# A preset output and an accumulating store in the last stage of an attention and FFN kernel

## The chip, the cores and the metric

The kernel runs on all eight cores of one Trainium2 chip, one batch entry of x on each core, without communication between them. The metric is device time in microseconds of the slowest core. A profile comes from one execution; its rows are those of the slowest core, core 3 here.

## The reference

For each of 8 batch entries x (2048 tokens by 1024 features, float32):

```
xn = (x - mean(x)) / sqrt(var(x) + 1e-5)            # per token
q, k, v = xn @ Wq.T, xn @ Wk.T, xn @ Wv.T           # 16 heads of 64
s = softmax((q @ k.T) / 8 * pmask) @ v              # pmask: 1, or sigmoid(w) between groups of tokens
W1q, W2q = ternary(W1), ternary(W2)                 # clip(round(W / (mean|W| + 1e-5)), -1, 1)
g = silu(relu(xn @ W1q.T + b1) @ W2q.T + b2)        # 1024 -> 4096 -> 1024
out = x + s * g
```

## The kernel before, in words

Everything stays transposed: features on the 128 partitions, tokens along the free dimension, cut into blocks of 512 tokens (`TS` is 4) and of 128 features (`DC` is 8). The FFN's 4096 hidden features are worked in four quarters (`NQ`). A quarter is 32 units ("F1", quarter, block of hidden features, block of tokens) that make `h`, and 32 units ("F2", quarter, output block `dc`, token block `ts`) that multiply `h` by the quarter's part of W2. A unit is eight matmuls of 128 by 128 by 512 into one PSUM bank (`eight`, line 338). The list `FFN` holds the 256 units in order; `F_OF` is a unit's place in it.

`build_slots` deals the units out: the first 177 go, with the projections, into free slots of the attention loop; the last 79, `TAIL`, run behind attention. `TAIL` begins in F2 of the third quarter; then come F1 and F2 of the last quarter, in this trace from about 844 and from 899 us. In `TAIL` the units take the eight PSUM banks in turn (`BANK`), and TensorE waits before a unit until the bank's last user was read out (`wait_out_of_psum`). `ON_ACT` lists the units that ScalarE reads out: F1 in `TAIL` (Relu, line 596) and the 32 units of the last F2, `LASTF2`. All other units VectorE reads out in `out_of_psum`: for F2 of quarter 0 it writes the partial sum `y` (bf16, with b2), for quarters 1 and 2 it adds the bank to `y` (line 679).

In the last F2 TensorE first multiplies an identity by the block of `y` (line 394) into the bank, and the eight products are added to it, so the bank holds the finished sum. ScalarE applies SiLU to the bank (line 605) into `gb` (two buffers) and issues the stores of `outT` (`send`, line 588), three blocks later. VectorE runs `product(n)`, the gated attention `s_of` times `gb` into `cb` (line 747, three buffers), and `result(n - 1)`, `cb` plus the block of x in `xr`, into `ot` (line 755, eight buffers; it waits until the store of eight blocks ago has landed). GpSimd (POOL) loads the blocks of x into `xr` (line 329): eight when attention is done, the next when F1 is done.

The ternary weights: SP loads a 128 by 1024 block into one of three buffers `stg` (line 305; it waits on `v_qz`, the count of quantised blocks), VectorE makes it ternary in two instructions (`quantise`, lines 697 and 702) into one of four buffers `wz`. The second waits until TensorE has finished the four units that used the buffer. Block n serves units 4n to 4n + 3. `quant_after(f)` says which block VectorE quantises after unit f: two blocks ahead, once in four units. `STAGE` is SP's order of loads, made from it; the loads of `gam`, over which the mean of |W| is taken, come earlier in the same list.

Each engine's program is written out by hand in the order in which it runs, and engines meet only in semaphores.

Of the kernel before, what the change touches and what calls it, by code (L numbers as in the profile page):

```python
# [17 lines left out]
DC = D // 128  # L18
# [17 lines left out]
RR = 24  # L36
# [44 lines left out]
ON_ACT = {u for u in TAIL if u[0] == "F1"} | set(LASTF2)  # L81
# [15 lines left out]
def quant_after(f):  # L97

    return f // 4 + 2 if f % 4 == 1 and f // 4 + 2 < NQZ else None
# [24 lines left out]
def build_nc():  # L124
# [45 lines left out]
    o_xr = o_att + 2048 * (ER + 4)  # L170
    xr = [at(o_xr + 2048 * i if i < 8 else o_xn + 2048 * (i - 8), 512, F32) for i in range(RR)]
    assert o_xr + 2048 * 8 <= o
    ot = [at(o_att + 2048 * i, 512, F32) for i in range(ER)]
    cb = [at(o_att + 2048 * (ER + i), 512, F32) for i in range(3)]
    gb = [at(o_att + 2048 * (ER + 3) + 1024 * i, 512, BF16) for i in range(2)]
    assert o_att + 2048 * (ER + 4) <= o
# [80 lines left out]
    d_xr = [sem(f"d_xr{i}") for i in range(RR)]  # L257
# [5 lines left out]
    a_exp, a_ln, a_rc, a_u = sem("a_exp"), sem("a_ln"), sem("a_rc"), sem("a_u")  # L263

# [4 lines left out]
    v_cb, v_o = sem("v_cb"), sem("v_o")  # L269
# [11 lines left out]
    def sync_program(e):  # L281
# [11 lines left out]
        for kind, i in STAGE:  # L293
# [6 lines left out]
            else:  # L300
                qi, j = i // 16, i % 16
                row = (qi * 8 + j % 8) * 128
                if i >= SR:
                    e.wait_ge(v_qz, i - SR + 1)
                e.dma_start(out=stg[i % SR][:], in_=(w1d if j < 8 else w2d)[row:row + 128, :]
                            ).then_inc(d_stg[i % SR], 16)


    def gpsimd_program(e):
# [12 lines left out]
        e.wait_ge(v_s, NITP)  # L322
        for i, u in enumerate(LASTF2):
            dc, ts = u[2], u[3]
            if i == ER:
                e.wait_ge(p_u, U_OF[("F1", NQ - 1, FCQ - 1, TS - 1)] + 1)
            if i >= RR:
                e.wait_ge(v_o, i - RR + 1)
            e.dma_start(out=xr[i % RR][:], in_=xT[dc * 128:(dc + 1) * 128, ts * 512:(ts + 1) * 512]
                        ).then_inc(d_xr[i % RR], 16)  # L330


    def tensor_program(e):
        def eight(out, stationary, moving, strips, first=True):

            for c in range(8):
                if not strips:
                    mm = e.matmul(out, stationary[:, c * 128:(c + 1) * 128], moving[c],  # L338
                                  start=(first and c == 0), stop=(c == 7))
                    continue  # L340
                for q in range(4):
                    mm = e.matmul(out[32 * q:32 * q + 32, :],  # L342
                                  stationary[:, c * 128 + 32 * q:c * 128 + 32 * q + 32], moving[c],
                                  start=(first and c == 0), stop=(c == 7), tile_position=(0, 32 * q))
            mm.then_inc(p_u, 1)

        def unit(u):
# [30 lines left out]
            elif u[0] == "F1":  # L378
                n = F_OF[u] // 4
                ts = u[3]  # L380
                if ts == 0:
                    e.wait_ge(v_qz, n + 1)
                eight(out, wz[n % QR], [xn[:, c * T + ts * 512:c * T + (ts + 1) * 512] for c in range(DC)], strips)
            else:
                n = F_OF[u] // 4
                qi, dc, ts = u[1], u[2], u[3]
                last = qi == NQ - 1
                if ts == 0:
                    e.wait_ge(v_qz, n + 1)
# [127 lines left out]
    def scalar_program(e):  # L517
# [67 lines left out]
        def send(n):  # L585
            dc, ts = LASTF2[n][2], LASTF2[n][3]
            e.wait_ge(v_o, n + 1)
            e.dma_start(out=outT[dc * 128:(dc + 1) * 128, ts * 512:(ts + 1) * 512],
                        in_=ot[n % ER][:]).then_inc(d_out[n % ER], 16)

        e.wait_ge(d_b1, 16)
        for u in TAIL:
# [5 lines left out]
            elif u in ON_ACT:  # L598
# [261 lines left out]
```

## Time and profile before

| what | us |
|---|---|
| median of 3 runs (lowest, highest) | 971.28 (969.71, 991.17) |
| span of the profiled execution, core 3 | 967.3 |
| spans of the eight cores | 965.1 to 967.3 |
| time of the profiled execution outside its span | not listed |
| TensorE busy in the span | 930.9 |
| VectorE busy | 758.8 |
| ScalarE busy | 627.5 |
| GpSimd busy | 27.4 |

The span goes from the first to the last instruction of a core. Busy times add the instructions of one engine; matmuls overlap in the pipeline, so their busy means are longer than their distance from start to start. "Idle before" is the time an engine stood before an instruction, with what ended it. DMA share is the mean busy share of the core's 16 DMA engines.

### The profile page before, as it was taken

To read this page: it belongs to the slowest core of one execution; us is meant where nothing else is said; L and a number is where in the kernel's file an instruction comes from. 1 tells how busy PE (TensorE), PEld (TensorE's weight loads), DVE (VectorE), ACT (ScalarE), POOL (GpSimd) and SP (SyncE) were. 2 spreads that over 40 slices of the span, in tenths; PEclk is the share of its full clock that TensorE was granted. 3 is DMA by queue.
4 is the path that set the end of the run, shared out by engine and by line. 5 is a ranking of instruction groups with operands and counts; after the bars stand their busy time and mean duration, and the time that the engine had idled before them with its cause. 6 is when DMAs were issued, how large, how long until landed. Compare 5 with 4: busy or idle time off the path is not lost.

```text
span 967.3 us, 32593 instructions; the slowest of 8 cores (965.1 to 967.3 us)
## 1 busy us (share of the span) xinstructions
PE 930.9 (96%) x12524; PEld 380.1 (39%) x12524; DVE 758.8 (78%) x1095; ACT 627.5 (65%) x739; POOL 27.4 (3%) x54
## 2 busy tenths in 40 slices
PE   2899999999999999999999999999999999999997
PEld 1443333333333333333333333333333333444443
DVE  3858879997788888888888888888788888732568
ACT  2566776777777777777777777777777775033322
POOL 0000000000000000000000000000000000100500
PEclk9999999999999999999999999999999999999999
DMA  8588696663110111121112110201110111631785
GB/s 211 145 228 258 238 297 207 228 222 113 35 45 26 44 47 46 45 46 45 28 43 46 46 46 25 62 30 46 35 46 25 45 46 46 170 114 66 207 286 183
DMA packets 30710, 100.71 MB, mean 104 GB/s; under 512 B 3680, under 2 KB 3680, under 8 KB 30304
## 3 DMA queue, kind: packets, MB, share of 16 engines
q1 hardware_dynamic: 20800, 75.56, 24.7%
q0 software_dynamic: 5152, 14.68, 7.4%
q10 hardware_dynamic: 4608, 8.39, 2.4%
q8 instruction: 104, 1.70, 0.7%
q14 instruction: 46, 0.38, 0.2%
HBM read 96.52 MB, written 8.39 MB: 108 GB/s over the span
## 4 chain that ended last, share of the span: by engine, by line
PE 86%; DVE 5%; DMA 4%; issue 3%; ACT 1%; DVEq 0%; SPq 0%; ACTq 0%
PE PS L342 41%; PE PS L472 14%; PE PS L456 13%; PE PS L338 11%; PE PS L371 3%; PE PS L490 2%; DMA arena<-xP 2%; DMA outT<-arena 2%; PE PS L413 2%; DVE arena L747 1%; ACT arena L560 1%; PE PS L404 1%; DVE arena L718 1%; DVE arena L683 0%; DVE arena L707 0%
## 5 line engine op out<-in xcount | busy, mean ns | idle before, releaser
L560 ACT ACTIVATE arena<-PS 128x1024 bf16<-128x1024 f32 x512 | 496.0, 1021 | 195.5 <-PE PS L456 195.5
L342 PE MATMUL PS<-arena 128*32 128x512 bf16 x7552 | 448.6, 379 | 1.1 <-DVE arena L667 1.1
L342 PEld LDWEIGHTS PS<-arena 128*32 128x32 bf16 x7552 | 203.2, 97 | 204.1 <-issue 1.8
L456 PE MATMUL PS<-arena 64*128 64x512 bf16 x1024 | 155.7, 381 | 2.8 <-ACT arena L560 2.6
L472 PE MATMUL PS<-arena 128*32 128x512 bf16 x2048 | 157.6, 384 | 0.3 <-DVE arena L707 0.3
L338 PE MATMUL PS<-arena 128*128 128x512 bf16 x672 | 151.2, 379 | 0.0
L713 DVE TENSOR_TENSOR arena<-arena 128x1024 bf16<-128x1024 bf16 x200 | 136.3, 681 | 0.4 <-ACT arena L560 0.4
L702 DVE SCALAR_TENSOR_TENSOR arena<-arena 128x1024 bf16<-128x1024 f32 x64 | 82.2, 1284 | 34.4 <-PE PS L338 24.8
L338 PEld LDWEIGHTS PS<-arena 128*128 128x128 bf16 x672 | 65.6, 98 | 79.3 <-issue 0.7
L667 DVE TENSOR_SCALAR arena<-PS,arena 128x512 bf16<-128x512 f32 x96 | 71.5, 746 | 17.6 <-PE PS L342 16.8
L718 DVE TENSOR_TENSOR arena<-arena 128x1024 bf16<-128x1024 bf16 x100 | 69.0, 690 | 7.8
L472 PEld LDWEIGHTS PS<-arena 128*32 128x32 bf16 x2048 | 31.6, 94 | 107.7 <-issue 107.3
L456 PEld LDWEIGHTS PS<-arena 64*128 64x128 bf16 x1024 | 29.9, 94 | 112.0 <-issue 111.6
L683 DVE TENSOR_REDUCE arena<-arena 128x1 f32<-128x2048 f32 x32 | 72.8, 2275 | 0.0
L596 ACT ACTIVATE arena<-PS,arena 128x512 bf16<-128x512 f32 x32 | 22.0, 687 | 51.9 <-PE PS L338 51.9
L679 DVE TENSOR_TENSOR arena<-arena,PS 128x512 bf16<-128x512 bf16 x64 | 43.6, 683 | 14.9 <-PE PS L342 10.1
L652 DVE TENSOR_SCALAR arena<-PS,arena 128x512 bf16<-128x512 f32 x32 | 24.0, 749 | 36.7 <-PE PS L342 36.1
L697 DVE TENSOR_SCALAR arena<-arena 128x1024 bf16<-128x1024 f32 x64 | 47.9, 748 | 0.8
L490 PE MATMUL PS<-arena 128*32 128x512 bf16 x424 | 41.4, 380 | 5.1 <-DVE arena L718 4.5
L605 ACT ACTIVATE arena<-PS 128x512 bf16<-128x512 f32 x32 | 19.1, 597 | 40.7 <-DVE arena L747 23.2
L571 ACT ACTIVATE arena<-arena 32x512 bf16<-32x512 f32 x64 | 39.7, 621 | 1.0
L413 PE MATMUL PS<-arena 128*128 128x512 bf16 x128 | 32.0, 396 | 4.7 <-DMA arena<-wvb 4.7
(51 smaller groups left out, 447.3 us busy)
## 6 DMA issues: line engine op xcount, KB each, us to landing
arena<-w1b SPq DMA_DIRECT2D x16, 1024.0 KB, 7.2
arena<-w1b SPq DMA_DIRECT2D x32, 512.0 KB, 3.7
arena<-w2b SPq DMA_DIRECT2D x16, 1024.0 KB, 7.4
arena<-w2b SPq DMA_DIRECT2D x32, 512.0 KB, 3.5
arena<-xP SPq DMA_DIRECT2D x16, 512.0 KB, 4.9
arena<-xT POOLq DMA_DIRECT2D x32, 256.0 KB, 10.0
outT<-arena ACTq DMA_DIRECT2D x32, 256.0 KB, 4.1
arena<-wvb POOLq DMA_DIRECT2D x2, 1024.0 KB, 14.8
```

The costliest lines, as they stand in the source:

```text
L338: mm = e.matmul(out, stationary[:, c * 128:(c + 1) * 128], moving[c], start=(first and c == 0), stop=(c == 7))
L342: mm = e.matmul(out[32 * q:32 * q + 32, :], stationary[:, c * 128 + 32 * q:c * 128 + 32 * q + 32], moving[c], start=(first and c == 0), st ...
L413: mm = e.matmul(bank(2 + tc % 2), xn[:, c * T + tc * 128:c * T + (tc + 1) * 128], wv[0][:, c * 512:(c + 1) * 512], start=(c == 0), stop=(c ...
L456: mm = e.matmul(bank(b + hh), kb[hp % 2][rows, kc * 128:(kc + 1) * 128], rhs, start=True, stop=True, tile_position=(64 * hh, 0))
L472: mm = e.matmul(bank(4)[32 * q:32 * q + 32, :], vt[:, col:col + 32], pt[gi % PR][:, 512 * (q // 2):512 * (q // 2) + 512], start=(kc == 0), ...
L490: mm = e.matmul(bank(5)[32 * q:32 * q + 32, :], ones32[:], two[q // 2][:, 512 * (q % 2):512 * (q % 2) + 512], start=first, stop=last, tile ...
L560: e.activation(out=pt[gi % PR][:], in_=PS[:, b:b + 1024], func=AF.Exp, scale=0.125, bias=-4.0).then_inc(a_exp, 1)
L667: e.tensor_scalar(out=h[:, fc * T + ts * 512:fc * T + (ts + 1) * 512], in0=src, scalar1=b1r[:, qi * FCQ + fc:qi * FCQ + fc + 1], scalar2=0 ...
L683: e.tensor_reduce(out=gred[:, i:i + 1], in_=gam[i % GR][:], axis=AX.X, op=ALU.add, apply_absolute_value=True).then_inc(v_gam, 1)
L702: e.scalar_tensor_tensor(out=wz[n % QR][:], in0=stg[n % SR][:], scalar=thr[k][:, 0:1], in1=lt[:], op0=ALU.is_gt, op1=ALU.subtract).then_in ...
L713: e.tensor_tensor(out=tt[g % TR][:], in0=pt[(2 * g) % PR][:], in1=pt[(2 * g + 1) % PR][:], op=ALU.add).then_inc(v_t, 1)
L718: e.tensor_tensor(out=tt[g % TR][:], in0=tt[g % TR][:], in1=tt[(g + 1) % TR][:], op=ALU.add).then_inc(v_f, 1)
```

## The change

The output is no longer x plus a product computed on chip and stored. SP copies x into `outT` from DRAM to DRAM, eight copies of 1 MB, one after every third staging load from number 11 to 32, and the last step adds s * g to it with a DMA that accumulates: GpSimd issues one for each of the 32 blocks (256 KB), from `cb`, which is now eight buffers deep; `product(n)` waits until the accumulate of eight blocks ago has landed. The loads of x, `result`, `ot`, `xr` and `send` are gone.

The identity products are gone. VectorE adds bank and `y` into `pre` (float32, three buffers), ScalarE applies SiLU to `pre`, and VectorE makes `product` one block later. ScalarE no longer reads those banks.

The last eight weight blocks (56 to 63) get buffers of their own, `wl`, and are quantised after every fourth unit of F1 of the last quarter, between the usual ones; `QZ_AT` is a block's place in the new order, and SP's loads and TensorE's waits go by it. The diff, cut to its core:

```diff
-ON_ACT = {u for u in TAIL if u[0] == "F1"} | set(LASTF2)
+ON_ACT = {u for u in TAIL if u[0] == "F1"}
...
-    return f // 4 + 2 if f % 4 == 1 and f // 4 + 2 < NQZ else None
+    n = f // 4
+    if f % 4 == 1 and n + 2 < NQZ - DC:
+        return n + 2
+    if f % 4 == 3 and NQZ - 2 * DC <= n < NQZ - DC:
+        return n + DC
+    return None
...
+QZ_AT = {n: k for k, n in enumerate(n for kind, n in STAGE if kind == "qz")}
...
+    cb = [at(o_att + 2048 * i, 512, F32) for i in range(ER)]
+    pre = [at(o_att + 2048 * (ER + i), 512, F32) for i in range(3)]
     gb = [at(o_att + 2048 * (ER + 3) + 1024 * i, 512, BF16) for i in range(2)]
-    assert o_att + 2048 * (ER + 4) <= o
+    wl = [at(o_att + 2048 * (ER + 4 + i), 1024, BF16) for i in range(DC)]
+    assert o_att + 2048 * (ER + 4 + DC) <= o
+
+    def wz_of(n):
+        return wl[n - (NQZ - DC)] if n >= NQZ - DC else wz[n % QR]
...
+                k = QZ_AT[i]
+                if k >= SR:
+                    e.wait_ge(v_qz, k - SR + 1)
+                e.dma_start(out=stg[k % SR][:], in_=(w1d if j < 8 else w2d)[row:row + 128, :]
+                            ).then_inc(d_stg[k % SR], 16)
+                if i % 3 == 2 and i // 3 - 3 in range(DC):
+                    dc = i // 3 - 3
+                    e.dma_start(out=outT[dc * 128:(dc + 1) * 128, :], in_=xT[dc * 128:(dc + 1) * 128, :]
+                                ).then_inc(d_cp, 16)
...
-        e.wait_ge(v_s, NITP)
-        for i, u in enumerate(LASTF2):
+        e.wait_ge(d_cp, 16 * DC)
+        for n, u in enumerate(LASTF2):
             dc, ts = u[2], u[3]
-            if i == ER:
-                e.wait_ge(p_u, U_OF[("F1", NQ - 1, FCQ - 1, TS - 1)] + 1)
-            if i >= RR:
-                e.wait_ge(v_o, i - RR + 1)
-            e.dma_start(out=xr[i % RR][:], in_=xT[dc * 128:(dc + 1) * 128, ts * 512:(ts + 1) * 512]
-                        ).then_inc(d_xr[i % RR], 16)
+            e.wait_ge(v_cb, n + 1)
+            e.dma_start(out=outT[dc * 128:(dc + 1) * 128, ts * 512:(ts + 1) * 512], in_=cb[n % ER][:],
+                        accum_op=ALU.add).then_inc(d_out[n % ER], 16)
+        for i in range(ER):
+            e.wait_ge(d_out[i], 16 * (len(LASTF2) // ER))
...
                 n = F_OF[u] // 4
                 qi, dc, ts = u[1], u[2], u[3]
-                last = qi == NQ - 1
                 if ts == 0:
-                    e.wait_ge(v_qz, n + 1)
+                    e.wait_ge(v_qz, QZ_AT[n] + 1)
                 if dc == 0:
                     wait_out_of_psum(e, [("F1", qi, fc, ts) for fc in range(FCQ)])
-                if last:
-                    wait_out_of_psum(e, [("F2", qi - 1, dc, ts)])
-                    e.matmul(out, ident[:], y[:, dc * T + ts * 512:dc * T + (ts + 1) * 512],
-                             start=True, stop=False)
-                eight(out, wz[n % QR], [h[:, c * T + ts * 512:c * T + (ts + 1) * 512] for c in range(FCQ)], strips,
-                      first=not last)
+                eight(out, wz_of(n), [h[:, c * T + ts * 512:c * T + (ts + 1) * 512] for c in range(FCQ)], strips)
...
-            elif u in ON_ACT:
+            elif u in LASTF2:
                 n = LASTF2.index(u)
-                e.wait_ge(p_u, U_OF[u] + 1)
+                e.wait_ge(v_u, EV_AT[u])
                 if n >= 2:
                     e.wait_ge(v_cb, n - 1)
                 else:
                     e.wait_ge(v_s, NITP)
-                e.activation(out=gb[n % 2][:], in_=bank(BANK[U_OF[u]]), func=AF.Silu).then_inc(a_u, 1)
-                if n >= 3:
-                    send(n - 3)
-        for n in range(len(LASTF2) - 3, len(LASTF2)):
-            send(n)
-        for i in range(ER):
-            e.wait_ge(d_out[i], 16 * (len(LASTF2) // ER))
+                e.activation(out=gb[n % 2][:], in_=pre[n % 3][:], func=AF.Silu).then_inc(a_g, 1)
...
+                elif qi == NQ - 1:
+                    n = LASTF2.index(u)
+                    e.wait_ge(v_u, EV_AT[("F2", qi - 1, dc, ts)])
+                    if n == 0:
+                        e.wait_ge(v_s, NITP)
+                    if n >= 3:
+                        e.wait_ge(a_g, n - 2)
+                    e.tensor_tensor(out=pre[n % 3][:], in0=yt, in1=src, op=ALU.add).then_inc(v_u, 1)
...
-            k = n // 8 % 2
+            k, i = n // 8 % 2, QZ_AT[n]
             e.wait_ge(v_thr, k + 1)
-            e.wait_ge(d_stg[n % SR], 16 * (n // SR + 1))
-            if n >= 1:
-                e.wait_ge(v_qz, n)
-            e.tensor_single_scalar(out=lt[:], in_=stg[n % SR][:], scalar=thrn[k][:, 0:1],
+            e.wait_ge(d_stg[i % SR], 16 * (i // SR + 1))
+            if i >= 1:
+                e.wait_ge(v_qz, i)
+            e.tensor_single_scalar(out=lt[:], in_=stg[i % SR][:], scalar=thrn[k][:, 0:1],
                                    op=ALU.is_lt).then_inc(v_lt, 1)
-            e.wait_ge(v_lt, n + 1)
-            if n >= QR:
+            e.wait_ge(v_lt, i + 1)
+            if QR <= n < NQZ - DC:
                 e.wait_ge(p_u, U_OF[FFN[4 * (n - QR) + 3]] + 1)
-            e.scalar_tensor_tensor(out=wz[n % QR][:], in0=stg[n % SR][:], scalar=thr[k][:, 0:1], in1=lt[:],
+            e.scalar_tensor_tensor(out=wz_of(n)[:], in0=stg[i % SR][:], scalar=thr[k][:, 0:1], in1=lt[:],
                                    op0=ALU.is_gt, op1=ALU.subtract).then_inc(v_qz, 1)
...
         def product(n):
             dc, ts = LASTF2[n][2], LASTF2[n][3]
-            e.wait_ge(a_u, EV_AT[LASTF2[n]])
-            if n == 0:
-                e.wait_ge(v_s, NITP)
-            if n >= 3:
-                e.wait_ge(v_o, n - 2)
-            e.tensor_tensor(out=cb[n % 3][:], in0=gb[n % 2][:], in1=s_of[dc][:, ts * 512:(ts + 1) * 512],
-                            op=ALU.mult).then_inc(v_cb, 1)
-
-        def result(n):
-            e.wait_ge(d_xr[n % RR], 16 * (n // RR + 1))
+            e.wait_ge(a_g, n + 1)
             if n >= ER:
                 e.wait_ge(d_out[n % ER], 16 * (n // ER))
-            e.wait_ge(v_cb, n + 1)
-            e.tensor_tensor(out=ot[n % ER][:], in0=cb[n % 3][:], in1=xr[n % RR][:], op=ALU.add).then_inc(v_o, 1)
+            e.tensor_tensor(out=cb[n % ER][:], in0=gb[n % 2][:], in1=s_of[dc][:, ts * 512:(ts + 1) * 512],
+                            op=ALU.mult).then_inc(v_cb, 1)
...
-            elif u[0] == "F2":
-                n = LASTF2.index(u)
-                product(n)
-                if n >= 1:
-                    result(n - 1)
+            if u in LASTF2 and LASTF2.index(u) >= 1:
+                product(LASTF2.index(u) - 1)
             if quant_after(F_OF[u]) is not None:
                 quantise(quant_after(F_OF[u]))
-        result(len(LASTF2) - 1)
+        product(len(LASTF2) - 1)
```

## Rows read from the trace of the kernel before

**Rows 1.** The page, part 1: busy time of the engines, share of the span, instructions.
```profile
PE 930.9 (96%) x12524; PEld 380.1 (39%) x12524; DVE 758.8 (78%) x1095; ACT 627.5 (65%) x739; POOL 27.4 (3%) x54
```
**Rows 2.** Table by stage: stretch, its length, busy engines (instructions), TensorE clock, DMA share, GB/s.
```profile
500.00:520.00 20.00, 20.00 (x320) 7.97 (x316) 15.67 (x27) 15.44 (x18) 0.53 (x1) 1.00 0.17 40
845.00:899.00 54.00, 54.00 (x252) 24.47 (x250) 16.24 (x17) 21.30 (x31) 0.00 (x0) 1.00 0.28 88
899.00:925.00 26.00, 26.00 (x122) 11.81 (x121) 18.33 (x26) 9.31 (x15) 13.17 (x24) 1.00 0.90 255
925.00:937.00 12.00, 12.00 (x57) 5.43 (x56) 5.38 (x9) 2.21 (x4) 0.00 (x0) 1.00 0.91 314
```
**Rows 3.** TensorE's timeline in the last F2: start, duration, instructions.
```profile
899.26 0.38 PE L394 MATMUL PS<-arena 128*128 128x512 bf16 x1
899.47 1.89 PE L338 MATMUL PS<-arena 128*128 128x512 bf16 x8
901.20 0.38 PE L394 MATMUL PS<-arena 128*128 128x512 bf16 x1
...
959.98 1.89 PE L338 MATMUL PS<-arena 128*128 128x512 bf16 x8
```
**Rows 4.** Groups by line, 899.2 to 962: busy, mean ns, idle before and releaser.
```profile
L747 DVE TENSOR_TENSOR arena<-arena 128x512 f32<-128x512 bf16 x31 | 21.2, 686 | 17.9 <-ACT arena L605 17.9
L755 DVE TENSOR_TENSOR arena<-arena 128x512 f32<-128x512 f32 x29 | 19.9, 686 | 7.7 <-DMA outT<-arena 7.7
L605 ACT ACTIVATE arena<-PS 128x512 bf16<-128x512 f32 x31 | 18.5, 597 | 39.4 <-DVE arena L747 23.2 <-PE PS L338 16.1
L697 DVE TENSOR_SCALAR arena<-arena 128x1024 bf16<-128x1024 f32 x6 | 4.5, 747 | 0.0
```
**Rows 5.** Timeline of the end, behind TensorE's last matmul.
```profile
962.02 0.60 ACT L605 ACTIVATE arena<-PS 128x512 bf16<-128x512 f32 x1 [1.35 <-PE PS L338]
962.09 3.01 ACTq L588 DMA_DIRECT2D outT<-arena  x4
962.79 0.69 DVE L747 TENSOR_TENSOR arena<-arena 128x512 f32<-128x512 bf16 x1
963.40 1.28 DVE L755 TENSOR_TENSOR arena<-arena 128x512 f32<-128x512 f32 x2
```
**Rows 6.** Timeline of VectorE's adds from PSUM in F2 of the third quarter.
```profile
831.03 1.91 DVE L679 TENSOR_TENSOR arena<-arena,PS 128x512 bf16<-128x512 bf16 x3
...
833.98 0.69 DVE L679 TENSOR_TENSOR arena<-arena,PS 128x512 bf16<-128x512 bf16 x1 [1.04 <-PE PS L338]
```
**Rows 7.** The page, part 5: ScalarE's exponent from SBUF to SBUF.
```profile
L571 ACT ACTIVATE arena<-arena 32x512 bf16<-32x512 f32 x64 | 39.7, 621 | 1.0
```
**Rows 8.** Timeline of VectorE in the last F2: a quantisation and the instruction behind it.
```profile
905.38 0.75 DVE L697 TENSOR_SCALAR arena<-arena 128x1024 bf16<-128x1024 f32 x1
...
906.29 1.28 DVE L702 SCALAR_TENSOR_TENSOR arena<-arena 128x1024 bf16<-128x1024 f32 x1 [0.17 <-DVE arena L697]
...
907.50 0.68 DVE L747 TENSOR_TENSOR arena<-arena 128x512 f32<-128x512 bf16 x1
```
**Rows 9.** The page, part 6: SP's staging loads, KB each, median us to landing.
```profile
arena<-w2b SPq DMA_DIRECT2D x32, 512.0 KB, 3.5
```
**Rows 10.** DMA of 831 to 845, 899 to 935, 943 to 967.3: packets, MB, share.
```profile
q0 software_dynamic: 640, 2.10, 61.3%
...
DMA packets 3476, 9.80 MB, mean 272 GB/s; under 512 B 536, under 2 KB 536, under 8 KB 3473
...
q10 hardware_dynamic: 2458, 4.46, 51.7%
```
**Rows 11.** Waits of SP's queue: us in total, times, longest.
```profile
SPq L304 <- DVE arena L702: 687.4, 55, 23.1
```
**Rows 12.** Timeline of POOL: the loads of x issued when F1 is done.
```profile
899.98 9.95 POOL L329 DMA_DIRECT2D arena<-xT  x18 [63.94 <-PE PS L338]
```
**Rows 13.** DMAs of lines 329 and 588, least, median and longest time to landing.
```profile
DMA to landing us min/median/max: 3.2/10.0/25.2
...
DMA to landing us min/median/max: 2.1/4.1/20.2
```

More of the change, by code:

```diff
@@ L35 @@
 ER = 8
-RR = 24
 PRE = [("K", 0, 0), ("Q", 0), ("K", 0, 1), ("K", 0, 2), ("K", 0, 3)]
@@ L168, in build_nc @@
     o += 5120
[L170 to L174, printed above, removed]
+    cb = [at(o_att + 2048 * i, 512, F32) for i in range(ER)]
+    pre = [at(o_att + 2048 * (ER + i), 512, F32) for i in range(3)]
     gb = [at(o_att + 2048 * (ER + 3) + 1024 * i, 512, BF16) for i in range(2)]
-    assert o_att + 2048 * (ER + 4) <= o
+    wl = [at(o_att + 2048 * (ER + 4 + i), 1024, BF16) for i in range(DC)]
+    assert o_att + 2048 * (ER + 4 + DC) <= o
+    def wz_of(n):
+        return wl[n - (NQZ - DC)] if n >= NQZ - DC else wz[n % QR]
     o_y = o
@@ L256, in build_nc @@
     d_stg = [sem(f"d_stg{i}") for i in range(SR)]
-    d_xr = [sem(f"d_xr{i}") for i in range(RR)]
+    d_cp = sem("d_cp")
     d_out = [sem(f"d_out{i}") for i in range(ER)]
@@ L263, in build_nc @@
     a_exp, a_ln, a_rc, a_u = sem("a_exp"), sem("a_ln"), sem("a_rc"), sem("a_u")
+    a_g = sem("a_g")
     v_c, v_sg, v_st, v_mv, v_xh = sem("v_c"), sem("v_sg"), sem("v_st"), sem("v_mv"), sem("v_xh")
@@ L268, in build_nc @@
     v_gam, v_gs, v_thr, v_lt, v_qz = sem("v_gam"), sem("v_gs"), sem("v_thr"), sem("v_lt"), sem("v_qz")
-    v_cb, v_o = sem("v_cb"), sem("v_o")
+    v_cb = sem("v_cb")
     def wait_out_of_psum(e, units):
@@ L302, in sync_program @@
                 row = (qi * 8 + j % 8) * 128
[L303 to L306, printed above, removed]
+                k = QZ_AT[i]
[7 more added lines that the diff above has]
+                                ).then_inc(d_cp, 16)
     def gpsimd_program(e):
@@ L320, in gpsimd_program, with eight @@
             e.dma_start(out=wq[:], in_=wqd[hp * 128:(hp + 1) * 128, :]).then_inc(d_wq, 16)
-        e.wait_ge(v_s, NITP)
-        for i, u in enumerate(LASTF2):
+        e.wait_ge(d_cp, 16 * DC)
+        for n, u in enumerate(LASTF2):
             dc, ts = u[2], u[3]
-            if i == ER:
-                e.wait_ge(p_u, U_OF[("F1", NQ - 1, FCQ - 1, TS - 1)] + 1)
-            if i >= RR:
-                e.wait_ge(v_o, i - RR + 1)
-            e.dma_start(out=xr[i % RR][:], in_=xT[dc * 128:(dc + 1) * 128, ts * 512:(ts + 1) * 512]
-                        ).then_inc(d_xr[i % RR], 16)
+            e.wait_ge(v_cb, n + 1)
[3 more added lines that the diff above has]
+            e.wait_ge(d_out[i], 16 * (len(LASTF2) // ER))
     def tensor_program(e):
-        def eight(out, stationary, moving, strips, first=True):
+        def eight(out, stationary, moving, strips):
             for c in range(8):
@@ L338, in eight @@
                     mm = e.matmul(out, stationary[:, c * 128:(c + 1) * 128], moving[c],
-                                  start=(first and c == 0), stop=(c == 7))
+                                  start=(c == 0), stop=(c == 7))
                     continue
@@ L343, in eight @@
                                   stationary[:, c * 128 + 32 * q:c * 128 + 32 * q + 32], moving[c],
-                                  start=(first and c == 0), stop=(c == 7), tile_position=(0, 32 * q))
+                                  start=(c == 0), stop=(c == 7), tile_position=(0, 32 * q))
             mm.then_inc(p_u, 1)
@@ L381, in unit @@
                 if ts == 0:
-                    e.wait_ge(v_qz, n + 1)
-                eight(out, wz[n % QR], [xn[:, c * T + ts * 512:c * T + (ts + 1) * 512] for c in range(DC)], strips)
+                    e.wait_ge(v_qz, QZ_AT[n] + 1)
+                eight(out, wz_of(n), [xn[:, c * T + ts * 512:c * T + (ts + 1) * 512] for c in range(DC)], strips)
             else:
@@ L583, in scalar_program @@
         recip(NITP - 1, 1)
[L585 to L589, printed above, removed]
         e.wait_ge(d_b1, 16)
```

2 lines of the change are left out of this document (1 added, 1 removed).

## The prediction

> **What bounds the kernel now.** I read five views in this order. The page first [rows 1]: TensorE is busy 96% of a 967.3 us span, so only a stretch in which it works for nothing, or stands, can give time back. Then a table by stage [rows 2]: from the middle of attention (500 to 520) through the last F1 quarter (845 to 899) and the last F2 quarter (899 to 962) TensorE is busy throughout at the full granted clock, 1.00; its idle time lies in the start and after 962. DMA is nearly idle in attention (share 0.17), 0.28 in F1, but 0.90 and 0.91 in the first 38 us of the last F2. The third view, TensorE's instructions in order [rows 3], shows what a block of the last F2 is: an identity product of line 394, then eight products of line 338. A block starts every 1.94 us (899.26, 901.20), of which the eight take 1.73 (899.47 to 901.20) and the identity product 0.21. The last block ends at 961.87.
>
> Fourth, the groups of this stretch [rows 4]: VectorE's product waits 17.9 us in three pieces on ScalarE, `result` 7.7 us on the stores that free `ot`, ScalarE 23.2 us on VectorE; TensorE, busy 26.00 of 26 and 12.00 of 12 us [rows 2], waits for none of these. So eight PSUM banks cover the stall of 920 to 928, and TensorE's instruction stream sets the pace up to 961.87. Fifth, the end [rows 5]: SiLU starts at 962.02, product at 962.79, sum at 963.40 (two of them, to 964.68), the last of four stores is issued near 964.8, span over at 967.3: a tail of 5.43 us behind TensorE. The execution outside the span is not listed; the median of the runs shown, 971.28, is 3.98 above the span, and I add that 3.98 to every span below.
>
> **The identity products go.** 32 of them at 0.215 us (1.942 less 1.727, [rows 3]) are 6.9 us of TensorE on the path. The last block then ends at 961.87 - 6.9 = 955.0. Bounds: 32 x 0.21 = 6.7 and 32 x 0.38 (the busy mean of one, which overlaps its neighbours) = 12.1; the start-to-start figure is the one that a queue feels.
>
> **VectorE adds, ScalarE reads SBUF.** Per block VectorE issues one PSUM add (like line 679, 0.69 us alone, three in 1.91, so 0.61 apart [rows 6]) and one product (0.69 alone, 0.61 to the next start in [rows 5]), 1.2 us of each 1.73. It loses `result`, equally long. If nothing overlapped it would be 1.38, still covered by 0.35 us a block; without that cover each 0.1 us over 1.73 costs 3.2 us. SiLU from SBUF in place of PSUM has no row; SiLU from PSUM takes 0.60, ScalarE's exponent from SBUF on as many elements 0.62 [rows 7]. I take 0.60; between half and double (0.3 and 1.2) it stays under the pace and moves the end by -0.3 to +0.6. The three `pre`, two `gb` hand over within 3 us of a block's end, and a bank is wanted again only 8 blocks (13.8 us) later.
>
> **The last eight quantisations move.** In F2 a quantisation holds VectorE for 2.1 us (905.38 to 907.50 [rows 8]); six fall there [rows 4]. In F1 they meet a VectorE busy 16.2 of 54 us [rows 2], since ScalarE evacuates F1; 6 x 2.1 = 12.7 us fits. What can hold them up is the queue before them: quantisations 52 to 55 wait for TensorE to free the four-deep `wz` ring; `wl` needs no such wait. Quantisation 55, the last held up, waits for unit 15 of 32, about 845 + 16 x 1.73 = 873, so all 64 are done by about 882, ahead of 899. Their loads (512 KB, 3.5 us landing [rows 9]) come one in 3.45 us with three buffers. So zero; if the cover failed, one late weight would hold TensorE by a load and a quantisation, 5.6 us.
>
> **Loads, stores and copy.** 32 xT loads (POOL) and 32 plain stores (ACT queue) go, with the 7.7 us store stalls. Eight 1 MB copies DRAM to DRAM are issued by SP between staging loads 11 to 32, inside attention. A copy is bounded by the store pace, 4 x 0.74 = 3.0 us (0.74 is 256 KB at 355 GB/s: 4.46 MB in 51.7% of 24.3 us [rows 10]), and by load and store in series, 4 x (1.07 + 0.74) = 7.2 us (1.07 is 256 KB at 245 GB/s: 2.10 MB in 61.3% of 14 us). 58 us at most of DMA, where 83% is idle. The load behind one lands up to 7.2 us later; SP waits for buffers 55 times, 687 us together, 12.5 each [rows 11], so loads are early by two intervals. Zero; without that cover up to 8 x 7.2 = 58.
>
> **The accumulating stores, the unknown.** POOL issues each after `v_cb`; behind it wait only the next ones. POOL issues 18 loads in 9.95 us, 0.55 each [rows 12]; even doubled that fits 1.73. The engines' time for one, p, has no row. Below: a plain store, 0.74. Above: load, SBUF read and store in series, 1.07 + 0.74 + 0.74 = 2.55; farther out, one DMA at a time at 4.0 us landing. I take 1.48, the store row [rows 10] with its incoming stream twice, since a store to the same rows of `outT` is the nearest row. That is under 1.73, so hidden. A new wait hangs on it: VectorE's product n waits for the landing of n - 8, with the next PSUM add queued behind it and TensorE eight banks behind that; 13.8 us against some 4.
>
> What else could be the limit: at TensorE's pace the accumulates move 256 KB twice through HBM in 1.73 us, 304 GB/s. The 36 us from 899, with DMA at 0.9, moved 272 GB/s on average [rows 10]; at that rate p = 524 KB / 272 = 1.93. The Trainium skill, HBM Reference, Specifications (TRN2), gives each core of a pair some 358 GB/s when both stream; by that p would be 1.46 and all hidden. The trace speaks against counting on it, though that window mixed three queues.
>
> **The tail.** Behind the last matmul: add 0.12 + 0.69, SiLU 0.15 + 0.60, product 0.17 + 0.69, hop to POOL 0.15, so issue at 955.0 + 2.57 = 957.6. Landing: 2.1 us is the least of a plain store, 3.2 the least and 10.0 the median of POOL's 256 KB loads [rows 13], a median that comes from queues of up to 18 [rows 12]. I take 4.0, the 3.2 plus one more stream of 0.74. Then 0.4 to the span's end, as now. Sum: 955.0 + 2.57 + 4.0 + 0.4 = 962.0, or 5.3 us under 967.3: of the 6.9 gained the longer tail (6.97 against 5.43) gives back 1.5. With 3.98 around it: **966.0**.
> The Trainium skill, DMA: Bandwidth & Descriptors, Anatomy of one DMA, fits a POOL-issued transfer with 2.0 us plus bytes over 436 GB/s, here 2.6 us; by it the estimate would be 964.6. No load in [rows 13] landed under 3.2.
>
> **The rivals.**
> B, the end eats the gain: the last accumulate lands late, 10.0 us as the median load does. 957.6 + 10.0 + 0.4 = 968.0, so 972.0. For it: read-modify-write adds a trip, and seven predecessors may still be under way. Against: at the end one block comes in 1.73 us, not 18 at once.
> C, the slower side: the accumulate stream is the bound. First issue: block 0 ends 901.2, add to 902.0, table load 1.28 and SiLU to 904.0, product after the next add to 904.9, issue 905.0; the span ends at 905.0 + 31p + 4.4. It takes over above p = 1.70, loses to the old kernel above p = 1.87, and costs 2% (986.7) above p = 2.49. With p = 1.93: 969.2, time 973.2; with 2.55: 988.5, time 992.4. TensorE would then show waits on VectorE and VectorE on `outT`. For it: the 272 GB/s row and that all eight cores do it at once. Against: 314 GB/s in 925 to 937 at share 0.91 [rows 2], which gives 1.67.
> D, the change doesn't deliver: copies or moved loads delay a weight in attention or F1. One block late in each of eight copies by 2 us gives 966 + 16 = 982. Against: the idle shares of [rows 2].
>
> **How the numbers follow.** Forecast 0.62 (963 to 969: landing 2.1 to 5, hops), B 0.12 (969 to 973), C 0.24 (half of it below p = 2.49, half above), D 0.02. Faster by over 2% (19.4 us, about what a measurement here can tell from no change) is out of reach, since all identity products and the whole tail are 12.3 us: 0.01 for an unseen gain. Slower by over 2%: C's upper half, 0.12, and part of D, 0.13 together. The rest, 0.86, is within. The range reaches from 962.5 to 985 (C up to p of 2.3): 0.59 + 0.12 + 0.09, about 0.8; the likeliest case alone is 963 to 969.
>
> **What would show it.** Right: line 394 gone, blocks 1.73 apart, the last matmul near 955, no TensorE wait in F2; no quantisation after about 882; `outT` accumulates landing in 4 to 6 us, VectorE not waiting on `outT`; eight copies in attention with DMA share up by under 0.1. Wrong: TensorE waiting on VectorE in F2 and VectorE on `outT` (C), a last landing near 10 us (B), staging waits before line 697 or TensorE waiting on quantisation (D).

## The result and the profile after

The changed kernel takes 978.84 us (median of 4 runs, 977.94 to 979.08) beside 971.03 before: ratio 1.0085, 95% interval 1.0068 to 1.0103. It is slower by 0.85%, inside the 2% called "within", where 966.0 was forecast. (Ratios here leave out executions in which one die ran at a lower granted clock.)

The profiled execution took 979.06 us, its slowest core 977.5. The page's busy times, which answer [rows 1], and the issues into `outT` (KB each, median us to landing; the row of the eight copies has no KB):

```profile
PE 923.6 (94%) x12474; PEld 377.2 (39%) x12492; DVE 760.9 (78%) x1095; ACT 628.2 (64%) x739; POOL 37.2 (4%) x54
```

```profile
outT<-arena POOLq DMA_DIRECT2D x32, 256.0 KB, 11.5
...
outT<-xT SPq DMA_DIRECT2D x8, 8.1
```

TensorE works 7.3 us less than before, as the 32 missing products let expect, and the span is 10 us longer. Now the stages, read as in [rows 2]: stretch, length, busy us of the engines, TensorE's clock, DMA share, GB/s.

```profile
845.00:899.00 54.00, 53.74 (x247) 24.50 (x251) 29.79 (x31) 20.61 (x30) 0.00 (x0) 1.00 0.39 117
899.00:925.00 26.00, 25.89 (x120) 11.73 (x120) 16.15 (x25) 10.74 (x16) 9.38 (x11) 1.00 0.72 84
925.00:937.00 12.00, 11.95 (x56) 5.49 (x56) 9.01 (x14) 4.38 (x7) 5.96 (x7) 1.00 1.19 120
937.00:962.00 25.00, 18.93 (x87) 8.41 (x86) 15.28 (x24) 7.58 (x13) 10.99 (x13) 0.97 1.20 142
962.00:977.50 15.50, 0.00 (x0) 0.00 (x0) 0.69 (x1) 0.00 (x0) 0.94 (x2) 0.50 0.56 82
```

TensorE works at the full granted clock (1.00) and is done at 956; then come 21 us without a matmul. From 925 on the DMA engines are busy all the time (share about 1.2, since packets overlap), and yet the table has only 120 and 142 GB/s, where [rows 2] had 255 and 314. Part of this gap is the way the bytes are counted. The page's totals are:

```profile
HBM read 96.52 MB, written 16.78 MB: 116 GB/s over the span
```

The run below whose stores don't add has the same 96.52 and 16.78 MB, so the read inside an accumulate is not in them. Counted as a read and a write, 120 and 142 GB/s would be 240 and 284, an estimate. Next the groups of 899 to 966, read as in [rows 4], and the landings of line 339, least, median and longest.

```profile
L339 POOL DMA_DIRECT2D outT<-arena x32 | 27.3, 852 | 240.7 <-DVE arena L747 239.4 <-issue 1.3
...
L747 DVE TENSOR_TENSOR arena<-arena 128x512 f32<-128x512 bf16 x32 | 21.9, 685 | 10.8 <-DMA outT<-arena 10.3 <-ACT arena L605 0.5
L678 DVE TENSOR_TENSOR arena<-arena,PS 128x512 f32<-128x512 bf16 x32 | 21.9, 685 | 31.2 <-PE PS L350 31.2
L605 ACT ACTIVATE arena<-arena 128x512 bf16<-128x512 f32 x32 | 20.0, 629 | 35.0 <-DVE arena L678 35.0
```

```profile
DMA to landing us min/median/max: 4.9/11.5/16.1
```

VectorE's product, which waited on ScalarE before, now waits 10.3 us for accumulates that free `cb`. They land 11.5 us after issue, not 4. At the end of the chain of waits (start, duration) two of them stand whole, then the last issue:

```profile
932.21 15.33 DMA outT<-arena
...
948.86 14.82 DMA outT<-arena
...
965.01 0.84 POOL outT L339
```

A chain that passes from a DMA to the product whose buffer it frees, and through the issue of that block to its DMA, shows a stream that sets the pace. The trace's packet records give its rate: 8.39 MB (each block counted once) from 908.3 to 972.8, 130 GB/s, 2.0 us a block. A packet carries one 2 KB row; most take 178 ns, but a tenth over 558, mean 272. The end by GpSimd's and the semaphores' records, which the views above leave out:

```
last accumulate issued        965.01 + 0.85
last five accumulates land    967.96  969.24  970.53  971.81  973.08
GpSimd's closing drain        973.15 + 4.15
span over                     977.5
```

The last five land 1.28 us apart; why they go faster than the stream before them was not tested. Then GpSimd's closing drain, an instruction that ends its program, stands alone for 4.15 us. In the kernel before, whose GpSimd had nothing to wait for at the end, it ran from 919.65 to 942.67 beside other work, and ended 2.1 us after the last of GpSimd's loads had landed (940.59).

### The profile page after: what moved, and what is told of

Read it like the earlier page. It is cut to its first block, busy times and chain, and to the rows that moved or that the text cites. A ratio compares the mean times of both kernels' runs of the same rounds, so it can differ in the third digit from the quotient of the medians.

```text
span 977.5 us, 32438 instructions; the slowest of 8 cores (969.5 to 977.5 us)
## 1 busy us (share of the span) xinstructions
PE 923.6 (94%) x12474; PEld 377.2 (39%) x12492; DVE 760.9 (78%) x1095; ACT 628.2 (64%) x739; POOL 37.2 (4%) x54
## 3 DMA queue, kind: packets, MB, share of 16 engines
HBM read 96.52 MB, written 16.78 MB: 116 GB/s over the span
## 4 chain that ended last, share of the span: by engine, by line
PE 86%; DMA 5%; DVE 4%; issue 2%; ACT 1%; DVEq 0%; POOL 0%; SPq 0%; ACTq 0%; POOLq 0%
PE PS L354 40%; PE PS L478 13%; PE PS L462 13%; PE PS L350 12%; DMA outT<-arena 3%; PE PS L383 3%; PE PS L496 2%; DMA arena<-xP 2%; PE PS L419 2%; ACT arena L566 1%; PE PS L410 1%; DVE arena L720 1%; DVE arena L685 0%; DVE arena L715 0%; DVE arena L709 0%
## 5 line engine op out<-in xcount | busy, mean ns | idle before, releaser
L350 PE MATMUL PS<-arena 128*128 128x512 bf16 x659 | 145.2, 379 | 0.8 <-issue 0.2
L678 DVE TENSOR_TENSOR arena<-arena,PS 128x512 f32<-128x512 bf16 x32 | 21.9, 685 | 31.2 <-PE PS L350 31.2
L605 ACT ACTIVATE arena<-arena 128x512 bf16<-128x512 f32 x32 | 20.0, 629 | 35.0 <-DVE arena L678 35.0
## 6 DMA issues: line engine op xcount, KB each, us to landing
outT<-arena POOLq DMA_DIRECT2D x32, 256.0 KB, 11.5
```

## The experiments

"Before" in each comparison is the kernel before on the same chip. The edits are cut to their core.

**Undoing one part at a time.** The accumulate as a plain store:

```diff
-                        accum_op=ALU.add).then_inc(d_out[n % ER], 16)
+                        ).then_inc(d_out[n % ER], 16)
```

> The 32 last stores are issued by POOL as before but as plain stores, without the add (so the output is s * g alone; the preset x is overwritten). Theory 1 (the read-modify-write is what takes 2.0 us a block): the waits of VectorE on outT (10.3 us) vanish, the last matmul ends near 955, the last landing near 961, and with POOL's drain of 4 us the span is about 966, the time 968 to 970. Theory 2 (POOL's software queue is slow whatever it carries): blocks still go at 2.0 us, VectorE waits on outT, time 977 to 979.

967.6 us, ratio 0.9974 (0.9962 to 0.9986), just under theory 1's range. The landings of GpSimd's plain stores and the stage in which the changed kernel was worst:

```profile
DMA to landing us min/median/max: 3.0/3.1/4.5
```

```profile
925.00:937.00 12.00, 12.00 (x57) 5.38 (x56) 8.94 (x15) 4.32 (x8) 3.78 (x7) 1.00 0.51 153
```

VectorE waits on `outT` nowhere; the median block lands 3.1 us after its issue, at a DMA share of 0.51 in place of 1.19. So all but the accumulate and the closing drain is as forecast, GpSimd's queue included. The drain is still there: last landing 963.10, drain 963.17 + 4.14. The closing waits moved from GpSimd to SyncE:

```diff
-        for i in range(ER):                       # gpsimd_program
-            e.wait_ge(d_out[i], 16 * (len(LASTF2) // ER))
+        for i in range(ER):                       # end of sync_program
+            e.wait_ge(d_out[i], 16 * (len(LASTF2) // ER))
```

> Only the final waits for the landings are moved from POOL to SP, so that POOL's closing drain can begin behind its last issue and not behind the last landing. Theory 1 (the drain of 4.15 us is a length of its own): it runs beside the landings, span down by about 4, time 974 to 975.5. Theory 2 (the drain itself waits for the DMAs that POOL issued, and then takes its time): unchanged, 978 to 979.5. The accumulates' pace should not change in either, about 2.0 us a block.

976.25 us, ratio 1.0053 (1.0031 to 1.0075), between the ranges of the two theories. The drain now begins at the last issue, as the last row of its chain shows (line 800 closes every program):

```profile
966.46 0.87 POOLq L800
```

By the record it lasts 9.04 us and ends 2.1 us after the last landing (973.41). So it does wait for the transfers, and starting it early saves about 2 of its 4.15 us. The identity products put back, accumulates kept:

```diff
-ON_ACT = {u for u in TAIL if u[0] == "F1"}
+ON_ACT = {u for u in TAIL if u[0] == "F1"} | set(LASTF2)
...
+                    e.matmul(out, ident[:], y[:, dc * T + ts * 512:dc * T + (ts + 1) * 512],
+                             start=True, stop=False)
```

> The identity products and ScalarE's reading of PSUM are back, VectorE makes only the product; accumulates, copies and moved quantisations stay. Theory 1 (the accumulate stream sets the end): TensorE is slower by 6.9 us, but the stream starts some 2 us earlier and sets the end as before, time 975 to 979. Theory 2 (the chain matmul, add, SiLU, product sets the pace and the accumulates only follow): slower than the changed kernel by the 6.9 us, 984 to 987.

Only two executions, 977.75 and 978.36, can be compared, too few for a ratio. TensorE now ends 6 us later, at 961.9, VectorE no longer waits on `outT`, and yet the accumulates run at 129 GB/s and the last lands at 971.73, 7.8 us after its issue: the stream sets the end at this pace of TensorE too. The old order of the quantisations:

```diff
-    if f % 4 == 1 and n + 2 < NQZ - DC:
-        return n + 2
-    if f % 4 == 3 and NQZ - 2 * DC <= n < NQZ - DC:
-        return n + DC
-    return None
+    return f // 4 + 2 if f % 4 == 1 and f // 4 + 2 < NQZ else None
```

> Only the order of the last eight quantisations is put back; six fall in the last F2 again and their staging loads too. Theory 1 (the accumulate stream sets the end, VectorE has room): VectorE needs 1.2 us a block plus 6 x 2.1, 51 of 55 us, and the staging loads add 3 MB to the DMA engines: time as the changed kernel's or up to 3 us more, 977 to 982. Theory 2 (the move of the quantisations cost time in F1): faster than the changed kernel by over 2 us, under 976.

982.65 us, ratio 1.01 (1.0055 to 1.0145), beside 1.0085 for the changed kernel; the intervals overlap. It is 0.65 us above theory 1's range and far from theory 2's. So no cost of the move shows, and it may have saved a few microseconds: 3 MB of weights now load beside the accumulates, and VectorE waits for the accumulates 11.9 us in place of 10.3.

```profile
DVE arena L742 <- DMA outT<-arena: 11.9, 9, 2.6
```

The accumulate undone, the rest kept:

```diff
+            e.dma_start(out=xr[i % RR][:], in_=xT[dc * 128:(dc + 1) * 128, ts * 512:(ts + 1) * 512]
+                        ).then_inc(d_xr[i % RR], 16)                    # gpsimd_program, RR = 16
...
+            e.tensor_tensor(out=cb[n % ER][:], in0=cb[n % ER][:], in1=xr[i % RR][:], op=ALU.add).then_inc(v_o, 1)
...
+            e.dma_start(out=outT[dc * 128:(dc + 1) * 128, ts * 512:(ts + 1) * 512],
+                        in_=cb[n % ER][:]).then_inc(d_out[n % ER], 16)  # scalar_program
```

> The accumulate alone is undone: POOL loads x when F1 is done (16 buffers), VectorE adds it in place to cb, ScalarE's queue issues plain stores, no copies; VectorE's adds of the partial sums and the moved quantisations stay. Theory 1 (the accumulate stream is the loss): VectorE now has three instructions of 0.6 us a block, 1.8 against TensorE's 1.73, so the last sum ends near 963 and the span near 966, time 966 to 970, faster than before. Theory 2 (the adds of the partial sums or the moved quantisations cost what was lost): 972 or more.

972.29 us, ratio 1.0027 (1.0016 to 1.0037): no gain either, and not theory 1's 966 to 970. The time is in theory 2's range, but its cause isn't the one: the plain-store run has the adds of the partial sums and the moved quantisations too, and takes 967.6. VectorE's three instructions take 1.80 us a block, over TensorE's 1.73, and its product (line 760) waits for stores, which share the DMA engines with the loads of x, 16 of them issued at once:

```profile
DVE arena L760 <- DMA outT<-arena: 5.7, 6, 1.5
```

**What in the accumulate is slow.** Two blocks in one DMA, so that rows are 4 KB long:

```diff
+            if n % 2 == 0:
+                continue
...
+            e.dma_start(out=outT[dc * 128:(dc + 1) * 128, (ts - 1) * 512:(ts + 1) * 512],
+                        in_=cb2[n % ER // 2][:], accum_op=ALU.add).then_inc(d_out[n % ER // 2], 16)
```

> Two neighbouring blocks go out in one accumulating DMA of 512 KB, with rows of 4 KB in place of 2 KB. Theory 1 (a latency per row or per DMA is what an accumulate loses above its streaming time): half the rows, half the loss; the stream comes to 1.7 us a block or less, VectorE's waits on outT shrink to under 3 us, time 970 to 975 although the last landing is that of 512 KB. Theory 2 (the bytes through HBM, twice 256 KB a block, are the limit): still 2.0 us a block, time 978 to 982.

978.03 us, ratio 1.0052 (1.0027 to 1.0077). The wait and the stage:

```profile
DVE arena L750 <- DMA outT<-arena: 7.0, 5, 1.8
```

```profile
925.00:937.00 12.00, 12.00 (x57) 5.44 (x56) 8.93 (x15) 4.42 (x7) 2.54 (x3) 1.00 1.08 135
```

512 KB at 135 GB/s are 3.9 us, or 1.94 a block: nearly as before. Longer rows at the same pitch don't help. No accumulate, but the same bytes, a plain store and a load of x for every block:

```diff
+            e.dma_start(out=xr[n % 16][:], in_=xT[dc * 128:(dc + 1) * 128, ts * 512:(ts + 1) * 512]
+                        ).then_inc(d_ld[n % 16], 16)                    # sync_program
...
-                        accum_op=ALU.add).then_inc(d_out[n % ER], 16)
+                        ).then_inc(d_out[n % ER], 16)
```

> As e1 (plain stores from POOL, output s * g alone), and SP loads the block of x of the same place into SBUF at the same moment, unused: the same bytes through HBM as the accumulates, on two queues. Theory 1 (the read inside the accumulate is waited for in its own queue): loads and stores overlap, TensorE sets the pace, no waits on outT, time as e1's or up to 1 us more, 967 to 969. Theory 2 (HBM bytes or DMA engines are the limit): blocks at 2.0 us, VectorE waits on outT some 10 us, time 975 to 979.

977.91 us, ratio 1.0051 (1.0029 to 1.0072). The stage and the issues (KB each, median us to landing):

```profile
925.00:937.00 12.00, 12.00 (x58) 5.40 (x56) 8.93 (x15) 4.32 (x8) 3.78 (x7) 1.00 1.00 242
```

```profile
arena<-xT SPq DMA_DIRECT2D x32, 256.0 KB, 15.4
outT<-arena POOLq DMA_DIRECT2D x32, 256.0 KB, 10.7
```

Stores that landed in 3.1 us now take 10.7, at a DMA share of 1.00 and only 242 GB/s, which is 2.17 us for the 512 KB of a block. So it isn't the addition: a read and a write of each block cost as much without it. The time itself, in theory 2's range, says less than this rate. VectorE waits on `outT` once, not the 10 us of theory 2:

```profile
DVE arena L757 <- DMA outT<-arena: 2.2, 1, 2.2
```

By the semaphores' records the last store lands at 970.53, and the end is set by the last of the unused loads (976.04), on which SyncE waits. Twelve of the first 24 blocks accumulated, 20 stored:

```diff
+ACCUMULATED = tuple(n for n in range(24) if n % 2 == 0)
```

> Only 12 of the 32 blocks (the even ones below 24) are accumulated; the other 20 get x loaded by SP, added by VectorE and are stored by ScalarE's queue. Theory 1 (accumulates at 2.0 us each are harmless when one comes in 3.5 us, and a last store outside POOL ends without its drain): VectorE needs 1.58 us a block on average, TensorE sets the pace, last matmul near 955, span 961 to 963, time 964 to 967, faster than both kernels. Theory 2 (loads, stores and accumulates together saturate the DMA engines, as in e3): VectorE waits on outT, time 969 to 973.

975.81 us, ratio 1.004 (1.0021 to 1.0058). Its waits and the issues in 905 to 975:

```profile
DVE arena L784 <- DMA outT<-arena: 12.4, 6, 5.5
```

```profile
outT<-arena ACTq DMA_DIRECT2D x20, 256.0 KB, 6.7
arena<-xT SPq DMA_DIRECT2D x12, 256.0 KB, 28.8
outT<-arena POOLq DMA_DIRECT2D x12, 256.0 KB, 12.4
```

The bytes are the same again (12 blocks read and written by accumulates, 20 loaded and stored). The time is some 4 us under the changed kernel's by the ratios, but above both theories' ranges, and still slower than the kernel before. After these three runs "the bytes are the limit" looked settled. It wasn't: all three kept one thing, 2 KB or 4 KB rows that lie 8 KB apart in DRAM.

**Where the rows lie.** Every block of x and of the output in one contiguous stretch (the copies, x and the host follow the same layout):

```diff
-    outT = nc.dram_tensor("outT", [D, T], F32, kind="ExternalOutput").ap()
+    outT = nc.dram_tensor("outT", [DC * TS * 128, 512], F32, kind="ExternalOutput").ap()
...
-            e.dma_start(out=outT[dc * 128:(dc + 1) * 128, ts * 512:(ts + 1) * 512], in_=cb[n % ER][:],
+            e.dma_start(out=outT[n * 128:(n + 1) * 128, :], in_=cb[n % ER][:],
                         accum_op=ALU.add).then_inc(d_out[n % ER], 16)
```

> The changed kernel with another layout of x and of the output in DRAM: each block of 128 x 512 elements is one contiguous stretch of 256 KB, where it was 128 rows of 2 KB at a pitch of 8 KB (the host only puts the blocks in order). The preset copies move whole contiguous megabytes. Theory 1, the place of the rows: the rows that the 16 DMA engines work on at one time lie 8 KB apart and fall together somewhere in the memory; then a block's accumulate goes from 2.0 us to under 1.73, the waits of VectorE on the output tile fall from 10 us to under 2, and the time is about 968 to 971 (the last landing follows TensorE by 6 to 8 us and GpSimd's closing 4.15 us stay). Theory 2, the bytes: a read and a write of 256 KB for every block on all eight cores at once are the limit wherever they lie; then 2.0 us a block, about 10 us of waits and 978 to 979, as the changed kernel.

972.27 us, ratio 0.9996 (0.9970 to 1.0023), 1.3 above theory 1's range and far under theory 2's. The same accumulates, the same bytes; VectorE waits on `outT` nowhere, and the landings are:

```profile
DMA to landing us min/median/max: 4.2/5.4/7.2
```

The profiled execution is a late one (978.44 us; this core's first accumulate goes out at 914.5, in the changed kernel 906.9), so its landings are read here, not its end. Only the pitch of the output changed, rows still 2 KB and apart (the copies and the host follow it):

```diff
-    outT = nc.dram_tensor("outT", [D, T], F32, kind="ExternalOutput").ap()
+    outT = nc.dram_tensor("outT", [D, T + 512], F32, kind="ExternalOutput").ap()
```

> The changed kernel with rows of the output 10 KB apart in DRAM instead of 8 KB (2,560 elements a row, of which 2,048 are used); everything else as in the changed kernel. Theory 1, the power of two: rows 8 KB apart fall on the same place of the memory and rows 10 KB apart spread; then it goes as with contiguous blocks, no more than 2 us of waits of VectorE on the output and about 971 to 973. Theory 2, rows that stand alone: any pitch costs as much; then 2.0 us a block, about 10 us of waits and 978 to 979.

971.03 us, ratio 1.0013 (1.0003 to 1.0022). The stage and the landings:

```profile
925.00:937.00 12.00, 12.00 (x57) 5.40 (x56) 8.94 (x15) 4.41 (x7) 5.89 (x8) 1.00 1.11 156
```

```profile
DMA to landing us min/median/max: 4.2/5.5/7.0
```

10 KB in place of 8 KB does what contiguous blocks do: 156 GB/s in place of 120, 256 KB in 1.68 us, about TensorE's pace (1.73), and no wait on `outT`. On this core the mean packet is 232 ns (272 with 8 KB) and a tenth take over 262 (558 with 8 KB). The commonest is 178 ns in both; it is the long ones that went. So the 8 KB pitch was the cause of the slow accumulates. Which part of the memory the rows shared was not measured, nor whether the power of two matters: 8 and 10 KB are the only pitches tried, and only with all eight cores running. With contiguous blocks and the closing waits on SyncE, an edit shown above:

> The contiguous blocks and also the closing waits on the output moved from GpSimd to SyncE. Theory 1 (place of the rows): about 2 us less than with the contiguous blocks alone, 966 to 969, which would be the first version with the accumulate that is not slower than the kernel before. Theory 2 (bytes): 976, as with the waits on SyncE and the old layout.

969.71 us, ratio 0.9973 (0.9951 to 0.9996): the change with both faults mended is a little faster than the kernel before. GpSimd's issues follow TensorE to the end, the last one right behind its predecessor:

```profile
955.18 0.85 POOL L341 DMA_DIRECT2D outT<-arena  x1 [0.88 <-DVE arena L747]
956.90 0.85 POOL L341 DMA_DIRECT2D outT<-arena  x1 [0.87 <-DVE arena L747]
958.63 0.85 POOL L341 DMA_DIRECT2D outT<-arena  x1 [0.88 <-DVE arena L747]
959.67 0.85 POOL L341 DMA_DIRECT2D outT<-arena  x1 [0.18 <-issue]
```

By the records the drain begins at 959.65, lasts 8.24 us and again ends 2.1 us after the last landing (965.79). The kernel before with contiguous blocks (the layout edit above on its loads and stores):

> The kernel before with the contiguous blocks for x and the output, nothing else changed. Theory 1, TensorE with the identity products is its bound and its transfers are hidden: the same time, within 1.5 us (970.5 to 973 beside 972), with faster landings. Theory 2, its loads and stores at 255 to 314 GB/s held it too: 968 or less.

969.02 us beside 969.97 on this chip, ratio 0.9986 (0.9975 to 0.9996): 0.95 us, inside theory 1's 1.5. Its stages in F2:

```profile
899.00:925.00 26.00, 26.00 (x123) 11.73 (x121) 19.08 (x28) 9.14 (x14) 13.17 (x24) 1.00 0.88 273
925.00:937.00 12.00, 12.00 (x57) 5.47 (x56) 10.38 (x16) 3.63 (x7) 0.00 (x0) 1.00 1.02 352
```

Its transfers go faster, 273 and 352 GB/s where [rows 2] had 255 and 314, and TensorE, busy throughout, hides nearly all of it. This is the fairer comparison for the layout: with contiguous blocks on both sides, the version with the accumulate (0.9973, on another chip) and the kernel before (0.9986) can't be told apart, since the intervals overlap.

**Without the accumulate, by the terms measured.** An identity product on every fourth block, eight loads of x early:

```diff
+IDENTITY = LASTF2[3::4]
+ADDED = [u for u in LASTF2 if u not in IDENTITY]
...
+    xr = [at(o + 2048 * i, 512, F32) for i in range(6)]                 # the staging buffers
+    xr += [at(o_att + 2048 * (ER + 4 + DC + i), 512, F32) for i in range(2)]
+    xr += [at(o_xn + 2048 * i, 512, F32) for i in range(16)]
```

> A version without the accumulate, made from the terms measured so far: x is loaded and added by VectorE and stored plainly; the first 8 loads of x go early, into the staging buffers that the moved quantisations leave free in F1, and the other 24 buffers' worth as in the run that undid the accumulate; every fourth block keeps its identity product, so that TensorE has about 1.78 us a block and VectorE three instructions on three blocks of four and two on the fourth, about 1.65 us. Theory 1 (the run that undid the accumulate lost 5.7 us to stores that queued behind the burst of loads, and its 1.80 us a block on VectorE were the bound): the waits on the output tile go under 1 us, TensorE paces with 1.78, and the time is about 966 to 968. Theory 2 (all eight cores' bytes in this stage are the limit, about 265 GB/s): 24 loads and 32 stores are 14.7 MB, 55 us from 904, so the end comes at about the same place as before, 969 to 972.

969.47 us beside 972.04, ratio 0.9967 (0.9947 to 0.9987): in theory 2's range, though a little faster than the kernel before. Waits on stores are left early in F2 (918 to 928), where theory 1 had under 1 us:

```profile
DVE arena L782 <- DMA outT<-arena: 4.1, 4, 2.9
```

The same with contiguous blocks:

> The version without the accumulate (identity product kept on every fourth block, 8 early loads of x) with the contiguous blocks. Its 4.1 us of waits on stores lay in the first 20 us of F2, under the burst of loads. Theory 1, the layout helps plain transfers as it helps the accumulate: these waits go under 1 us and the time goes to 965 to 968 (969.5 before). Theory 2, plain stores, which take no read of the output, have nothing to gain from it: 969 to 970.

964.75 us beside 969.97, ratio 0.9944 (0.9930 to 0.9958): the fastest of all here, faster than both kernels, and 4.3 us under the kernel before with the same layout on the same chip (969.02).

```profile
DVE arena L782 <- DMA outT<-arena: 2.6, 5, 1.2
```

The median landing of its stores is 2.2 us, with the old layout 3.6. So the layout helps plain transfers too, if less than theory 1 said of the waits (2.6 us, not under 1); the two ratios' intervals still overlap.

## Why the prediction was wrong

By its own steps, [rows 3] onward:

| step | forecast | measured |
|---|---|---|
| last matmul done | 955.0 | 956.0 |
| VectorE add + product, a block | 1.2 to 1.38 | 1.37 (685 + 685 ns) |
| SiLU from SBUF | 0.60 | 0.63 |
| GpSimd's issue | "doubled at most" (1.1) | 0.85 |
| accumulate, a block | 1.48 | 2.0 |
| last issue | 957.6 | 965.0 |
| last landing after it | 4.0 | 8.1 |
| from there to the span's end | 0.4 | 4.4 |
| span | 962.0 | 977.5 |
| time outside the span | 3.98 | 1.56 |

**Right.** The identity products' 6.9 us left TensorE's path in full, the sum on VectorE and SiLU from SBUF were covered, and GpSimd's longer issue had room (the plain-store run is all of this, with the drain). The copies cost nothing that shows: landing 8.1 us each (7.2 was the forecast's upper bound), with TensorE busy 337.56 of the 340 us around them, as before. The quantisations were done by 881.3, against 882 forecast. Their price of zero holds; a gain of a few microseconds isn't separated from it.

That the change would stay within 2% came true by another path than forecast: as a loss, and not as a gain of 5.3 us. The span missed by 15.5 us: 7.4 at the last issue, 4.1 at the landing behind it, 4.0 from there to the end. In the run with a 10 KB pitch the same three are 0.6, 2.1 and 4.0, so the price of an accumulate is worth some 8.8 of them.

**The failed step: the price of one accumulate.** The text bounded it by 0.74 and 2.55 us and took 1.48, the store row with its stream twice. It is 2.0. The other sum stood in the text: 524 KB at the 272 GB/s of [rows 10] is 1.93, rival C, priced at 973.2. C is what happened, with the marks named for it, except that TensorE, ahead by eight banks, hardly waited. At 2.0 C's own formula, from the measured first issue of 906.9 (905.0 forecast), gives 906.9 + 62 + 4.0 = 972.9 for the last landing, which was 973.1.

The nearest row was thus the wrong choice: of [rows 10] the prediction took the rate of the store stream alone, and the row in which loads and stores shared the engines was the one like this stage. The "for" of C (all eight cores at once) was not the cause by itself. The rows of `outT` lie 8 KB apart; with 10 KB, on all eight cores as well, the same accumulates keep the pace of 1.73, and the step's 1.48 would have been harmless. The landing of 4.0 was too short even then: at that pitch the median is 5.5, the last one 6.1. The Trainium skill, DMA: Bandwidth & Descriptors, Latency and other measured facts, holds a rule that the prediction did not use: row pitches at large powers of two slow DMA copies in HBM; it advises a pitch padded by a few KiB, which restored the rate there, or contiguous tiles. It gives this for pitches from 512 KiB; these runs show a slow pitch at 8 KB and both cures, and no run tests the power of two. By the Trainium skill, HBM Reference, Specifications (TRN2), which the prediction cited, the price would have been 1.46, an estimate; at this pitch the trace disagrees (2.0).

**The second: "0.4 to the span's end, as now".** The tail of the kernel before ends on ScalarE. Here GpSimd waits last, and its drain adds 4.15 us behind the last landing, 2.1 if it begins earlier. No row of before shows it at the end (there it was over by 942.67), but the change moved the final wait to another engine, and that step was not priced.

**The third, the other way:** 3.98 around the span was the median less the profiled span, from different executions. In the runs here the time of an execution lies 1.5 to 1.6 us above its span for both kernels; this took 2.4 us off. Sum: 966.0 + 15.5 (span) - 2.4 = 979.1.

## What to carry to other kernels

When a change makes a DMA do more per byte, take its price from a stage in which reads and writes already share the engines, not from a lone stream; and before calling bytes the limit, change the rows' pitch in DRAM, a small edit, which here took an accumulate from 2.0 us to the 1.73 of TensorE's pace. Give the kernel before the same layout before counting the gain. When the last wait moves to another engine, ask what that engine does between its last wait and the end of the program.

## What the runs showed of the hardware that was not expected

- 2 KB rows 8 KB apart: a tenth of the accumulate's packets take over 445 to 566 ns (eight cores); 10 KB apart, over 214 to 276. Commonest in both: 178 ns a row, against some 85 ns for a row of a plain store (4 KB packets of two rows, median 171 ns).
- GpSimd's closing drain takes 4.15 us when it begins behind the last landing, and ends 2.1 us after it when it begins before (three kernels: 942.67 after 940.59, 975.50 after 973.41, 967.89 after 965.79).
- An accumulate costs GpSimd 0.85 us to issue, a plain store 0.54.
- Plain stores of 256 KB land in 3.1 us alone and in 10.7 beside as many loads at the 8 KB pitch, with DMA share 1.00 at 242 GB/s.
- The profile counts the bytes of an accumulate once: HBM totals are the same with the add and without it.
